# A transformer block with two attentions and an MLP: a new order of the engines' work in the first attention, and other stage boundaries

**Trace summary.** The page is one execution under the profiler, slowest core; times in us unless marked ns, Lnnn a source line. Parts: engine busy times, 40 slices in busy tenths (PEclk is TensorE's granted clock), DMA queues, the critical chain, the costliest instruction groups (busy, mean ns, idle before and its releaser), DMA issues. The chain is left out here.

```text
span 2369.9 us, 79421 instructions
## 1 busy us (share of the span) xinstructions
PE 2107.0 (89%) x28672; PEld 1613.7 (68%) x28672; DVE 1602.5 (68%) x3857; ACT 1197.6 (51%) x2449; POOL 942.2 (40%) x1551
## 2 busy tenths in 40 slices
PE   5988888888865999999999969859999999999699
PEld 3555555555534777777777759847777777777598
DVE  3677777777734777777777738646777777777386
ACT  1566666666632444444444438624444444444386
POOL 1455555555533333333333205433333333333055
PEclk7899999999956999999999989969999999999899
DMA  3000000000001111111111101111111111111011
GB/s 109 2 1 0 0 0 0 0 0 0 1 15 35 29 28 27 27 27 27 27 27 27 28 16 36 45 28 29 28 27 27 27 27 27 27 27 28 16 34 38
DMA packets 68751, 54.30 MB, mean 23 GB/s; under 512 B 7684, under 2 KB 66992, under 8 KB 68528
## 3 DMA queue, kind: packets, MB, share of 16 engines
q1 hardware_dynamic: 68656, 53.04, 9.2%
HBM read 10.54 MB, written 8.39 MB: 8 GB/s over the span
## 5 line engine op out<-in xcount | busy, mean ns | idle before, releaser
L795 POOL TENSOR_TENSOR b_unit<-b_rot_c,b_rot_s 128x256 f32<-128x256 f32 x512 | 387.7, 778 | 811.6 <-DVE b_rot_s L1076 509.5
L559 DVE TENSOR_REDUCE a_row_max<-quad 128x2 f32<-128x256 f32 (+1 forms) x512 | 261.0, 551 | 110.2 <-PE quad L415 107.2
L1075 DVE TENSOR_TENSOR b_rot_c<-bank,b_tab_c 128x512 f32<-128x512 f32 x256 | 176.6, 690 | 228.4 <-ACT b_sq_all L1185 221.0
L281 POOL TENSOR_SCALAR_AFFINE_SELECT a_probs<-a_probs 128x256 f32<-128x256 f32 x512 | 196.8, 409 | 267.7 <-ACT a_probs L676 266.0
L676 ACT ACTIVATE a_probs<-quad 128x768 f32<-128x768 f32 x256 | 207.7, 811 | 174.1 <-PE quad L427 152.8
L1185 ACT ACTIVATE b_sq_all<-bank 128x512 f32<-128x512 f32 x256 | 152.5, 596 | 267.0 <-PE bank L846 267.0
L1039 DVE TENSOR_REDUCE b_row_max<-quad 128x4 f32<-128x512 f32 (+1 forms) x256 | 198.8, 819 | 105.5 <-PE quad L895 105.5
L1166 ACT ACTIVATE b_probs<-quad 128x1280 f32<-128x1280 f32 x128 | 158.7, 1240 | 177.9 <-PE quad L925 177.9
L844 PE MATMUL bank<-b_hT_hi,b_w_qk_hi 128*128 128x256 f32 x512 | 175.3, 342 | 34.1 <-DVE b_rot_s L1076 25.9
L1076 DVE TENSOR_TENSOR b_rot_s<-bank,b_tab_s 128x512 f32<-128x512 f32 x256 | 174.2, 680 | 0.0
L1092 DVE TENSOR_TENSOR b_heads<-b_unit,b_rep 128x512 f32<-128x512 f32 x256 | 164.2, 683 | 0.0
(11 more groups left out here) (173 smaller groups left out, 5680.3 us busy)
## 6 DMA issues: line engine op xcount, KB each, us to landing
b_rep<-b_rn SPq DMA_DIRECT2D x256, 128.0 KB, 2.6
out<-c_res SPq DMA_DIRECT2D x64, 128.0 KB, 1.8
xa<-L_attn_x_dram SPq DMA_DIRECT2D x32, 128.0 KB, 2.1
a_sel_raw<-a_sel_dram SPq DMA_DIRECT2D x1, 1024.0 KB, 8.3
b_sq_all<-b_w_qk_dram SPq DMA_DIRECT2D x2, 512.0 KB, 3.7
c_w<-c_w_dram SPq DMA_DIRECT2D x2, 342.0 KB, 3.1
b_rope<-b_rope_dram SPq DMA_DIRECT2D x1, 512.0 KB, 3.3
b_sq_all<-b_w_v_dram SPq DMA_DIRECT2D x2, 256.0 KB, 4.2
```

What stands on the lines that cost most here:

```text
L281: nc.gpsimd.affine_select(out=diag, in_=diag, pattern=[[0, 2], [1, 128]], compare_op=ALU.is_ge, fill=0.0, base=0, channel_multiplier=-1).t ...
L559: nc.vector.tensor_reduce(row_maxs[par][:, i, h:h + 2], pair_s[:, :, cols], AX.X, ALU.max).then_inc(max_set, 1)
L795: nc.gpsimd.tensor_tensor(g["unit"][u][:, half, :], g["rot_c"][u % 2][:, half, :], g["rot_s"][u % 2][:, 1 - half, :], ALU.add).then_inc(s_ ...
L1075: nc.vector.tensor_tensor(g["rot_c"][u % 2][:], src, g["tab_c"][:, u % 2], ALU.mult).then_inc(s_["rot"], 1)
```

**Timings so far.**

| | us |
|---|---|
| median of 3 runs | 2367.39 (2364.01 to 2370.98) |
| profiled execution, its own time | 2371.49 |
| profiled execution, span | 2369.9 |
| TensorE busy in the span | 2107.0 (89%) |
| VectorE busy in the span | 1602.5 (68%) |
| TensorE busy in 500 us of the first attention (120 to 620 us) | 439.62 |
| VectorE busy in these 500 us | 381.75 |
| TensorE busy between 700 and 720 us (into the first window stage) | 0.95 |
| TensorE busy between 1380 and 1400 us (into the first MLP) | 8.89 |

**Computes.**

```python
def shift_token(t):
    t1, t2 = jnp.split(t, 2, axis=-1)
    t2 = jnp.pad(t2, ((0, 0), (1, 0), (0, 0)))[:, :-1]
    return jnp.concatenate([t1, t2], axis=-1)
...
def _layer(x, wqkv, qs, ksc, wo, lg, lb, w1, b1, w2, b2):
    h = shift_token(x)
    q, k, v = jnp.split(h @ wqkv, 3, axis=-1)
    ...
    o = local_attention(q, k, v)
    x = x + o @ wo
    h = shift_token(x)
    mu = h.mean(-1, keepdims=True)
    var = h.var(-1, keepdims=True)
    h = (h - mu) / jnp.sqrt(var + 1e-05) * lg + lb
    a, g = jnp.split(h @ w1 + b1, 2, axis=-1)
    return x + (a * jax.nn.gelu(g, approximate=False)) @ w2 + b2
...
x = x + _L0_attn_ref(_layernorm(x), W_qkv, W_out)
z = _layernorm(x)
for l in range(2):
    z = _layer(z, ...)
return x + z
```

**Patch.** In the first attention the pieces of a period stand at other places on TensorE, VectorE and ScalarE: the third and fourth weighing, the reciprocals of the denominators, the transpose and the copy of the next input, the swapped projection (now ahead of the straight one), and the statistics for the second norm, in two parts. The block of constants is gone: constants and weights of the window stage are loaded at the start of the stage ahead, in buffers that exist from the start of the kernel, and the scaled tables are computed in the first periods of the stage ahead. The MLP's weights are loaded during the window stage and split at its end. The one-row moves ahead of the MLP are matmuls with shifted identity matrices into PSUM, followed by copies, and stand in the MLP's own block; the block ahead of it is gone.

```diff
@@ -78,41 +78,52 @@
+        window = window_weights(nc, ctx)
+        attention_stage(nc, t, m, quad, banks, window)
         m["half_stats"] = sb("half_stats", [128, 2, SEQS * TILES, 6])
-        window = window_buffers(nc, ctx)
+        window_buffers(nc, ctx, window)
         mlp = mlp_buffers(nc, ctx, window)
-        constants(nc, ctx, t, window, mlp)
         with nc.Fori(0, DEPTH) as layer:
-            window_stage(nc, t, m, quad, banks, window, layer)
-            mlp_stage(nc, t, m, banks, mlp, layer, out)
...
+def load_weights(sp, t, w, at):
+
+    for name in ("w_qk", "w_v", "w_o", "scales"):
+        dst = w[name] if name in ("w_qk", "w_v") else w[name][:]
+        sp.dma_start(dst, t["b_" + name][at]).then_inc(w["sems"]["w_in"], 16)
+
+
+def high_weights(nc, w):
+
+    for name in ("w_qk", "w_v"):
+        nc.scalar.activation(w[name + "_hi"][:], w[name], ACT.Copy).then_inc(w["sems"]["w_hi"], 1)
+
+
+def low_weights(nc, w):
+
+    for name in ("w_qk", "w_v"):
+        nc.vector.tensor_tensor(w[name + "_lo"][:], w[name], w[name + "_hi"][:].bitcast(F32),
+                                ALU.subtract).then_inc(w["sems"]["w_lo"], 1)
+
+
+def scaled_tables(nc, w, side):
+
+    for half in range(2):
+        sc = w["scales"][:, 2 * side + half:2 * side + half + 1]
+        nc.vector.tensor_scalar(w["tab_c"][:, side, half, :], w["rope"][:, side, 0, :], sc, None, ALU.mult
+                                ).then_inc(w["sems"]["tables"], 1)
+        nc.vector.tensor_scalar(w["tab_s"][:, side, half, :], w["rope"][:, side, 1, :], sc, -1.0 if half else 1.0,
+                                ALU.mult, ALU.mult).then_inc(w["sems"]["tables"], 1)
+
+
...
+            load_weights(sp, t, window, 0)
+            for name in ("rope", "head_sum", "mask_q", "mask_k", "head_row"):
+                sp.dma_start(window[name][:], t["b_" + name]).then_inc(window["sems"]["const_in"], 16)
...
             def project_qk(s, par):
-                pe.wait_ge(xT_set, count(s, 1))
...
             def project_swapped(s, par):
-
+                pe.wait_ge(xT_set, count(s, 1))
...
                         scores(p, k, par)
-                    if k == 4 and live(p - 1):
-                        transpose_max(p - 1)
+                    if k == 6 and live(p - 2):
+                        weigh(p - 2, 2, par)
+                    if k == 8 and live(p - 2):
+                        weigh(p - 2, 3, par)
                     if live(p):
                         if k in (0, 2, 8):
                             spread(p, {0: 1, 2: 2, 8: 3}[k])
                         if k == 11:
                             project_v(p, par)
+                    if k == 0 and live(p - 2):
+                        weigh(p - 2, 1, par)
+                    if live(p + 1):
+                        if k == 1:
+                            transpose_x(p + 1)
+                        if k == 3:
+                            project_swapped(p + 1, 1 - par)
                     if live(p - 1):
-                        if k in (5, 9):
-                            place_max(p - 1, k // 9, 1 - par)
+                        if k == 3:
+                            transpose_max(p - 1)
+                        if k in (5, 11):
+                            place_max(p - 1, k // 11, 1 - par)
                         if k == 13:
                             weigh(p - 1, 0, 1 - par)
-                    if live(p - 2):
-                        if k in (0, 5, 10):
-                            weigh(p - 2, {0: 1, 5: 2, 10: 3}[k], par)
-                        if k in (14, 15):
-                            project_out(p - 2, k - 14)
+                    if live(p - 2) and k in (14, 15):
+                        project_out(p - 2, k - 14)
                     if live(p + 1):
-                        if k == 2:
-                            transpose_x(p + 1)
-                        if k == 4:
+                        if k == 5:
                             project_qk(p + 1, 1 - par)
-                        if k == 7:
-                            project_swapped(p + 1, 1 - par)
                         if k == 12:
                             spread(p + 1, 0)
...
-            def norm_stats(s, st, mv, st_sem, mv_sem, done):
+            def norm_sums(s, st, st_sem, mv_sem):
...
+
+            def norm_moments(s, st, mv, st_sem, mv_sem, done):
...
             def period(p, par):
                 for k in range(16):
-                    if k == 12 and live(p - 2):
-                        normalize(p - 2, 1)
+                    if isinstance(p, int) and p == 0:
+                        next_weights(k)
                     if k % 2 == 0 and live(p):
                         row_max(p, k, par)
-                    if k == 10 and live(p - 3):
-                        dve.wait_ge(xa_set, count(p - 3, 1))
-                        norm_stats(p - 3, stats2, mean_var2, stats2_set, mv2_set, z_set)
-                    if live(p - 1):
-                        if k == 0:
-                            cut_rest(p - 1, 1 - par)
-                        if k == 2:
-                            cut_low(p - 1)
-                        if k == 4:
-                            set_max(p - 1, 1 - par)
-                    if k == 14 and live(p):
-                        cut_high(p, par)
                     if live(p - 2):
-                        if k in (1, 11):
-                            align_den(p - 2, k // 11)
-                        if k == 3:
-                            normalize(p - 2, 0)
+                        if k in (1, 9):
+                            align_den(p - 2, k // 9)
+                        if k in (3, 11):
+                            normalize(p - 2, k // 11)
                         if k == 15:
                             dve.wait_ge(out_mm, count(p - 2, 2, 1))
                             nc.vector.tensor_tensor(xa[:, rows(p - 2), :], xa[:, rows(p - 2), :],
                                                     bank_m[:, 0:T].rearrange("p (t d) -> p t d", d=D), ALU.add).then_inc(xa_set, 1)
-                    if k == 1 and live(p - 1):
-                        cut_middle(p - 1)
-                    if k in (5, 9) and live(p - 1):
-                        add_max(p - 1, k // 9, 1 - par)
+                    if live(p - 1):
+                        if k == 0:
+                            cut_rest(p - 1, 1 - par)
+                        if k == 1:
+                            cut_middle(p - 1)
+                        if k == 2:
+                            cut_low(p - 1)
+                        if k == 3:
+                            set_max(p - 1, 1 - par)
+                        if k in (5, 11):
+                            add_max(p - 1, k // 11, 1 - par)
+                    if k == 14 and live(p):
+                        cut_high(p, par)
+                    if live(p - 3):
+                        if k == 8:
+                            dve.wait_ge(xa_set, count(p - 3, 1))
+                            norm_sums(p - 3, stats2, stats2_set, mv2_set)
+                        if k == 14:
+                            norm_moments(p - 3, stats2, mean_var2, stats2_set, mv2_set, z_set)
                     if live(p + 1):
-                        if k == 6:
-                            dve.wait_ge(qk_mm, count(p + 1, 1))
+                        if k == 5:
+                            dve.wait_ge(swap_mm, count(p + 1, 1))
                             if live(p):
                                 dve.wait_ge(qk_set, count(p, 1))
+                            nc.vector.tensor_tensor(rot_s[:], bank_7[:].rearrange("p (a t) -> p a t", a=2), rope_s[:],
+                                                    ALU.mult).then_inc(rot_s_set, 1)
+                        if k == 7:
+                            dve.wait_ge(qk_mm, count(p + 1, 1))
                             nc.vector.tensor_tensor(rot_c[:], bank_6[:].rearrange("p (a t) -> p a t", a=2), rope_c[:],
                                                     ALU.mult).then_inc(rot_c_set, 1)
-                        if k == 7:
-                            dve.wait_ge(swap_mm, count(p + 1, 1))
-                            nc.vector.tensor_tensor(rot_s[:], bank_7[:].rearrange("p (a t) -> p a t", a=2), rope_s[:],
-                                                    ALU.mult).then_inc(rot_s_set, 1)
                     if k == 13 and live(p + 2):
                         dve.wait_ge(x_in[par], landed(p + 2, par))
-                        norm_stats(p + 2, stats, mean_var, stats_set, mv_set, xn_set)
+                        norm_sums(p + 2, stats, stats_set, mv_set)
+                        norm_moments(p + 2, stats, mean_var, stats_set, mv_set, xn_set)
 
             periods(dve, period)
...
-                    if k in (0, 2, 8) and live(p):
-                        set_slots(p, {0: 1, 2: 2, 8: 3}[k], par)
+                    if k in (0, 2) and live(p):
+                        set_slots(p, {0: 1, 2: 2}[k], par)
```

(189 more changed lines are left out.)

66 lines of the change are left out of this document (13 added, 53 removed).

**Forecast.** TensorE, busy 439.6 of 500 us, was taken as nearly setting the attention's pace. From 2367 us, 32 + 11 + 6 + 14 - 4 = 59 us were to go, giving 2308 us, range 2285 to 2334.

**Outcome.** The edit saved 0.51% of the run time.

The changed kernel takes 2354.18 us (median of 5 runs, 2351.22 to 2359.56) against 2367.28 us before in the same series. The ratio is 0.9949, with a 95% interval from 0.9932 to 0.9966. The forecast was 2308 us.

The account below looks back on a forecast made before the run.

Parts of the forecast that it names:

- The boundaries: Four boundaries between stages: 11 us and 6 us into the window stages, 14 us ahead of the MLPs.
- the work moved: Work moved into the stage ahead of a boundary was to cost perhaps 4 us.
- the 6.5 and 8 us that were to remain: Time left at the first boundary, some 6.5 us, and ahead of the MLP, about 8 us.
- 11 us forecast into the first window stage: First boundary, 17.5 us: constants' block, weights' landing and scaled tables go, some 6.5 us remains, saving 11 us.
- 7 us and 6.9 us into each MLP: Ahead of each MLP, short matmuls with copies replace one-row transfers in 14.9 us: 7 us back, twice.
- 6 us and about 6 us into the second window stage: The second layer's start has no constants' block to lose: 6 us saved.
- The order in the attention: First attention's steady periods: two TensorE waits go, 45 us in 32 periods; some returns behind row maxima, 32 us counted.
- two waits: TensorE's waits for the normalised output and the transposed input: 35.1 us in 25 periods, 1.4 us each.
- The strongest way to the other side: Attention periods grow by 1.2 us, 38 us in all, exceeding the boundaries' 27 us: about 2378 us; slower 0.03.

Follow-up runs that it names:

- the two edits: Changed kernel with the fourth slots copied at place 8 again and four extra unused matmuls ahead of the value projection: 2316.86 us, ratio 0.9785.

**Why the prediction was wrong.**

The direction held; the size did not: 59 us were forecast and 13 us came. The main cause is TensorE's granted clock in the first attention. With the new order it falls from 2.4 to 1.2 GHz for about 3.5 us in 18 of 25 periods, its mean from 120 to 620 us is 0.94 where it was 1.00, and this costs 29.9 us. With the quiet stretch before the fall filled by seven useless matmuls the clock was 1.00, a period took 19.24 us instead of 20.18 us on average, and the kernel took 2324.3 us instead of 2354.2 us. The same matmuls elsewhere in the period did not end the falls, and the time was 2362.75 us. Dense work by itself is not the cause: with the stretch filled TensorE was busy for 473.4 of 500 us, against 459.2 us.

- **The boundaries, 31 us forecast less 4 us for the work moved: right in the main.** The changed boundaries with the old order in the attention took 2340.9 us, 27.0 us less than before. That this is the forecast's net to the us is in part luck: the spans of the two profiled executions differ by 31.5 us, so the 4 us for moved work do not show there, and the 6.5 and 8 us that were to remain at two of the boundaries were estimates without a row (5.9 and 7.9 us came). The terms held one by one: 11 us forecast into the first window stage and 11.6 us in the traces, 7 us and 6.9 us into each MLP, 6 us and about 6 us into the second window stage.
- **The order in the attention, 32 us forecast: the step that failed.** I took two waits out of each period, 1.4 us together, and let 0.4 us of them come back behind the row maxima. On top of the boundaries the order made the kernel 13.3 us slower (2354.2 against 2340.9 us). With the clock held by the filled stretch it brought 16.6 us (2324.3 against 2340.9 us). Three things were missing.
  - *A new wait.* The first scores of heads 12 to 15 need the fourth pair of slots, the buffers of their queries and keys. ScalarE copied it at place 8; the change puts it behind the high part and the reciprocals at place 9, and TensorE waits 0.86 us there, 21.7 us in 25 periods. It could have been read from the diff, since the order of ScalarE's work is in it. At full clock a period of the new order took 19.24 us, 0.4 us less than the 19.65 us before, where 1.0 us was forecast. With the copy back at place 8 a period at full clock took 18.93 us.
  - *TensorE's busy time.* I took all the idle time saved as time saved. With the copy back at place 8 TensorE idled 1.0 us less in a period at full clock, as forecast, but was busy 0.3 us longer (17.51 against 17.23 us), so the period fell by 0.7 us. Why the same work keeps it busy longer is not shown.
  - *The clock.* I took the matmuls' durations as fixed. By the diff, the change moved a weighing of 16 matmuls out of place 10, just ahead of the value projection, to place 8, and put the new wait behind what remained; no run put the weighing back alone. Periods with a fall took 20.4 to 20.7 us, so the mean period, 20.18 us, is longer than before.
- **The strongest way to the other side:** I named a swapped projection waiting behind the reciprocals on ScalarE and scores delayed by two VectorE products, together 1.2 us in each period. The first wait is 0.3 us long, 6.7 us in 500 us, and the waits behind the row maxima fell from 21.7 to 10.0 us. The loss came through ScalarE's order all the same, at another semaphore, and through the clock.

The wait alone is not the whole cause. With it removed by the earlier copy, the clock still fell nine times in 500 us (mean 0.97, 2340.03 us); with the earlier copy and four filling matmuls it was 1.00, and the kernel took 2316.86 us. That is 24.0 us less than the boundaries alone: so much this order brings of the 32 us forecast, once the slots come earlier and the clock holds, filling included. Some 2 us of it are of the time ahead of 120 us, where the two profiled executions already differed in clock (0.50 and 0.59 in the first two periods with the boundaries alone, 1.00 with the two edits).

What stays open is which property of the stretch counts. In slices of a quarter of a us, the emptiest 2 us of each period held 0.9 us of TensorE work in the order before and 1.1 us in the changed kernel, yet the clock before stayed at 1.00; the changed kernel also had seven periods with the same wait and no fall. Shown is that filling this stretch ends the falls, that taking away its longest wait makes them fewer (nine for 18), and that the same work elsewhere does not end them.

The Trainium skill, page "TensorE: Matmul & The Clock Gate", section "HAM oscillation — how this bites in real kernels", describes a loop in which TensorE waits in each turn and so starts the next part of each turn at half its clock. The traces agree in kind: the fall returns in 18 of 25 periods. They differ in the wait: there it is one of some 3 to 5 us for a transfer, here one of 0.86 us for a copy on ScalarE.

**What to carry to other kernels.**

When TensorE's work is spread anew within a period, look at the granted clock of the profile in slices of about a tenth of a period, and not only at the waits: in this kernel fewer waits, 38.4 us instead of 56.8 us in 500 us, came with a slower attention. Keep TensorE work beside the places where a wait must stay, and when a copy is moved on one engine, follow who needs it first on the others. Judge a change with two halves by running one without the other, since here the boundaries' 27.0 us hid the order's loss of 13.3 us.

**What the runs showed of the hardware that was not expected.**

A gap of 0.86 us, in a slice of 2 us with 1.14 us of TensorE work, was followed by some 3.5 us at 1.2 GHz, on an engine that was busy for 459.2 of 500 us; the same gap was in the periods without a fall, and 2 us with 0.9 us of work, in each period of the kernel before, were followed by none. Matmuls whose products nobody uses made the kernel faster: some 0.8 us of them in each period took 29.9 us off. The boundary moves by matmuls with shifted identities were cheap: two matmul calls for the statistics (384 and 192 columns) took 1.2 us from the first start to the last end; before, the first transfer was issued 3.4 us ahead of the copy that waited for them all.
